# Local transformer as one pipeline per layer, and linear attention's spread in bf16

**Profiler page.** How to read it: one execution, slowest core, us unless ns; L and a number is a source line. 1 busy time by engine, 2 the same in 40 slices (tenths; PEclk the granted TensorE clock), 3 DMA queues, 4 the chain that set the end, 5 groups by cost and what they waited for, 6 DMA issues and landing times. The chain is left out here.

```text
span 3068.7 us, 55194 instructions
## 1 busy us (share of the span) xinstructions
PE 2687.8 (88%) x21248; PEld 1681.8 (55%) x21268; DVE 2044.1 (67%) x4287; ACT 1582.1 (52%) x3097; POOL 1094.2 (36%) x800
## 2 busy tenths in 40 slices
PE   8985899989799799999999799788877898877898
PEld 4552455566676566666666466465643344333565
DVE  5668999945644555546664666365547999997654
ACT  4334788862523444444554556265547667643422
POOL 3201000001143344434443445054326778764400
PEclk9995899989899899999999899998999999999899
DMA  1000000001130200000000000000013434431000
GB/s 56 1 4 1 2 3 3 3 2 62 46 95 22 86 1 1 1 1 1 1 1 1 29 1 1 1 1 1 1 45 117 144 132 145 145 135 64 1 1 14
DMA packets 34228, 105.41 MB, mean 34 GB/s; under 512 B 3456, under 2 KB 14592, under 8 KB 33200
## 3 DMA queue, kind: packets, MB, share of 16 engines
q1 hardware_dynamic: 31952, 97.69, 9.3%
q0 software_dynamic: 2016, 4.19, 0.4%
HBM read 94.01 MB, written 7.86 MB: 33 GB/s over the span
## 5 line engine op out<-in xcount | busy, mean ns | idle before, releaser
L2121 POOL TENSOR_TENSOR many_probs<-many_probs,many_rinv 128x2048 f32<-128x2048 f32 (+7 forms) x128 | 269.6, 2106 | 358.5 <-DVE many_rinv L2161 358.5
L1101 DVE TENSOR_REDUCE heads_halfmax<-heads_qmajor 128x1 f32<-128x512 f32 x512 | 316.5, 683 | 32.7 <-PE heads_qmajor L962 29.3
L3509 DVE TENSOR_TENSOR_SCAN stream_state<-stream_decay,stream_state 128x512 f32<-128x512 f32 x256 | 306.9, 1237 | 0.8 <-ACT stream_decay L3341 0.5
L1066 ACT ACTIVATE weights<-heads_kmajor 128x1024 f32<-128x1024 f32 x256 | 259.3, 1026 | 71.8 <-PE heads_kmajor L974 66.4
L2090 ACT ACTIVATE many_probs<-many_score,many_negmax 128x1024 f32<-128x1024 f32 (+7 forms) x256 | 187.4, 737 | 173.2 <-DVE many_negmax L2145 173.2
L2145 DVE TENSOR_REDUCE many_negmax<-many_score 128x1 f32<-128x1024 f32 (+7 forms) x256 | 184.5, 752 | 106.0 <-PE many_score L2019 104.3
L3179 PE MATMUL stream_yacc<-stream_state,ident 128*128 128x512 f32 x512 | 249.1, 614 | 0.4 <-POOL stream_state L3471 0.4
L3341 ACT ACTIVATE stream_decay<-weights,mamba_negA 128x512 f32<-128x512 f32 x256 | 173.0, 689 | 112.5 <-DVE stream_state L3509 111.3
L3471 POOL TENSOR_TENSOR stream_state<-XN,stream_state 128x1024 f32<-128x1024 f32 x85 | 200.2, 2359 | 81.6 <-DVE stream_state L3509 81.3
L2027 PE MATMUL many_ring<-ident,many_probs 128*128 128x128 f32 x1152 | 174.6, 279 | 23.4 <-POOL many_probs L2121 6.5
L3500 DVE TENSOR_TENSOR stream_state<-stream_bspread,stream_du 128x1024 f32<-128x1024 f32 x128 | 153.8, 1202 | 46.6 <-POOL stream_du L3447 38.6
(11 more groups left out here) (590 smaller groups left out, 6009.0 us busy)
## 6 DMA issues: line engine op xcount, KB each, us to landing
XN<-mamba_crows SPq DMA_DIRECT2D x85, 512.0 KB, 3.7
stream_crow<-mamba_crows SPq DMA_DIRECT2D x43, 512.0 KB, 3.7
weights<-in_w_dram SPq DMA_DIRECT2D x1, 6148.0 KB, 17.8
weights<-in_w_dram SPq DMA_DIRECT2D x1, 4274.0 KB, 12.9
weights<-in_w_dram SPq DMA_DIRECT2D x1, 3296.0 KB, 10.8
swiglu_pairs<-swiglu_fetched SPq DMA_DIRECT2D x1, 2310.0 KB, 10.5
weights<-in_w_dram SPq DMA_DIRECT2D x1, 2112.0 KB, 8.1
swiglu_fetched<-swiglu_pairs SPq DMA_DIRECT2D x4, 528.0 KB, 7.3
```

The costliest lines, as they stand in the source:

```text
L1066: nc.scalar.activation(probs_of(k).rearrange("p (a n) -> p a n", a=2), kmajor[:, at:at + 2, :], ACT.Exp, scale=SC).then_inc(exp_done, 1)
L1101: nc.vector.tensor_reduce(halfmax[:, g % 2, at, h % 2:h % 2 + 1], qmajor[:, (2 * n + j) % 3, :], AX, ALU.max).then_inc(max_done, 1)
L2121: nc.gpsimd.tensor_tensor(pair, pair, rinv[:, n % 4, :].unsqueeze(2).broadcast_to([P, 2, wide]), ALU.mult).then_inc(norm_done, 1)
L3509: nc.vector.tensor_tensor_scan(h[:, part(half)], decay[:, (2 * g + half) % DECAYS, :], h[:, part(half)], 0.0 if half == 0 else h[:, BANK - ...
```

**Old kernel.**

- median of 3 runs: 3070.49 us
- the profiled execution's own time: 3070.49 us
- its span, first to last instruction: 3068.7 us
- PE busy: 2687.8 us (88%)
- DVE busy: 2044.1 us (67%)
- ACT busy: 1582.1 us (52%)
- POOL busy: 1094.2 us (36%)
- mean granted clock of PE: 0.941 of full speed
- linear attention, its phase: about 20 to 209 us
- local transformer, layers: 1701.3 to 1979.7 and 1979.7 to the mlp's end

**Computes.**

```python
def _layer(x, ...):
    h = shift_token(x)                      # channels 64..127 come from the token before
    q, k, v = split(h @ wqkv)               # 8 heads of 64
    q = l2norm(q) * qs; k = l2norm(k) * ksc
    q, k = rotary_xpos(q, k)                # q*cos*scale + rotate_half(q)*sin*scale; k with 1/scale
    o = local_attention(q, k, v)            # windows of 64, each looks at itself and the one before
    x = x + o @ wo
    h = shift_token(x)
    ...                                     # layer norm, a * gelu(g), x + h @ w2 + b2
```

**Modification.** One phase `local_layer` per layer takes the place of `rotary_scale_phase`, `rotary_qkv` and `local_attention` of both batches. Its steps run from n = -4; the tile that is projected is two tiles ahead of the one whose scores are made, across the border of the batches. The score banks go from four to two, those of the q/k projection from four to two, and v, the output projection and their adds share one bank; cosine and sine parts lie in Y and HT, and q is kept for three tiles. Square root and reciprocal become one power on POOL, and the table scaling runs inside the phase. In the linear attention the inverse norms are split into three bf16 parts (high, middle, low) that stand on 3 x 16 rows of one moving tile, so that one bf16 matmul over 96 rows gives the spread; the copies of the three parts are made by POOL, ACT and DVE. The spread lags 13 steps in place of 12, the output projection 15 in place of 13, and the second mix goes to another bank.

Linear attention:

```diff
+    SPREAD_LAG, PROJECT_LAG = 13, 15
-        select = ph.sb("select", [P, 16, DH])
+        select = ph.sb("select", [96, 16, DH], BF16)
-        wide = ph.sb("wide", [P, 2, BANK])
+        wide = ph.sb("wide", [96, 2, BANK], BF16)
...
             def spread(b, u):
                 half, c = u // 8, u % 8
                 if c == 0:
-                    pe.wait_ge(wide_done, 4 * (2 * b + half + 1))
+                    for r in range(3):
+                        pe.wait_ge(stacked[r], 4 * (2 * b + half + 1))
...
+            def stack_middle(b, half):
+                act.wait_ge(split_done, 4 * (2 * b + half) + 2)
+                for j in range(4):
+                    nc.scalar.activation(wide[32:48, half, j * P:(j + 1) * P], rest[32 * j:32 * j + 16, half, :],
+                                         ACT.Copy).then_inc(stacked[1], 1)
...
+                if g in (TPB - 1, 2 * TPB - 1):
+                    for half in range(2):
+                        i = 2 * (g // TPB) + half
+                        pool.wait_ge(norm_done, i + 1)
+                        for j in range(4):
+                            nc.gpsimd.tensor_copy(wide[0:16, half, j * P:(j + 1) * P],
+                                                  norm[32 * j:32 * j + 16, half, :]).then_inc(stacked[0], 1)
+                            pool.wait_ge(stacked[0], 4 * i + j + 1)
...
+                nc.vector.tensor_copy(high[:, half, :], norm[:, half, :]).then_inc(split_done, 1)
+                dve.wait_ge(split_done, at + 1)
+                nc.vector.tensor_tensor(rest[:, half, :], norm[:, half, :], high[:, half, :],
+                                        ALU.subtract).then_inc(split_done, 1)
+                dve.wait_ge(split_done, at + 2)
+                nc.vector.tensor_copy(middle[:, half, :], rest[:, half, :]).then_inc(split_done, 1)
+                dve.wait_ge(split_done, at + 3)
+                nc.vector.tensor_tensor(low[:, half, :], rest[:, half, :], middle[:, half, :],
+                                        ALU.subtract).then_inc(split_done, 1)
```

```diff
+def local_layer(nc, m, w, l, Z, tables, qT, kT, v, bands):
+    N, LEAD = 2 * NT, 2
...
+        STEPS = range(-2 * LEAD, N + 5)
+        def tile_of(n):
+            return n // 2 + LEAD
...
+            def project_qk(q):
...
+                if q >= 1:
+                    pe.wait_ge(sq_done, 2 * q)
+                    pe.wait_ge(cs_done, 3 * q)
...
+            def turn_qk(q):
+                for k in range(2):
+                    to = claim("Q", q, k)
+                    pe.wait_ge((addq_done, kn_done)[k], q + 1)
...
             def scores(n):
...
+                pe.wait_ge(act_kept, kept_by_act("Q", g, 1))
+                if n == 0:
+                    pe.wait_ge(rows_kept, 1)
+                else:
+                    pe.wait_ge(exp_done, 4 * n)
...
+            def rotate(q):
+                pool.wait_ge(cs_done, 3 * q + 3)
...
+                if q >= 1:
+                    for k, added in enumerate((addq_done, addk_done)):
+                        nc.gpsimd.tensor_tensor(rotated[:, q % 3, k, :], cospart[:, q % 2, k, :], sinpart[:, q % 2, k, :],
+                                                ALU.add).then_inc(added, 1)
+                pool.wait_ge(clamp_done, 2 * q + 2)
+                nc.gpsimd.tensor_tensor(norms[:, q, :], sumsq[:, q % 2, :], m.neghalf[:], ALU.pow).then_inc(norm_done, 1)
...
+            for n in STEPS:
+                q = tile_of(n)
+                if n % 2 == 0:
+                    if 0 <= q - 1 < NT:
+                        rotate(q - 1)
+                    if 0 <= n - 1 < N:
+                        scale_probs(n - 1)
+                else:
+                    if 0 <= n - 1 < N:
+                        scale_probs(n - 1)
```

**Effect.** The edit saved 1.0% of the run time.

The changed kernel takes 3042.58 us in the median of 4 runs (3034.78 to 3045.19), against 3070.68 us for the kernel before in runs on the same chip: a ratio of 0.9899, 95% interval 0.9887 to 0.9912, so 1.0% faster. I had said 3034 us, with a range of 2996 to 3052.

A forecast was written before the change was run, and what follows sets the result against it. TensorE was taken to bound attention and linear attention, VectorE the projection, with 51 us per layer of filling, draining and tables. The spread's 17.5 us and the pipeline's 18.9 make 36.4 off 3070.5: 3034 us, range 2996 to 3052.

The forecast's parts named there:

- The spread: Linear attention: 32 f32 spreads become bf16, 20.5 us less on TensorE, minus 3 us of stalls, worth 17.5 us.
- GpSimd's chain sets the tile: Local layers' steady tile: the path through GpSimd, with a power of 3.4 us, makes a tile cost 11.7 us.
- Upper: 0.20 per column: Upper bound for GpSimd's 128x16 power: 0.20 + 16 x 0.20 = 3.4 us, the value taken; lower bound 1.01.
- a power below 2.4 us: Cheap-power rival, local layers: TensorE bounds the tile at 10.6 us, 28.1 and 25.8 us saved, 3007 us; chance 0.27.
- The first scores: Start of a local layer: first scores at about 22 us after its begin, the second at 26.7.
- Fourteen intervals of 11.7: Local layer from score 1 to score 29: 14 intervals of 11.7 us, 163.8 us, to 190.5.
- I leave the sum as it is: TensorE's clock in the pipeline: idle stretches might make it fall again and again; nothing was added to the sum.
- The tail: End of a local layer: 14.2 us from the last scores, at 200, to the layer's end at 214.2.
- In between, a power of 2.5 to 3.1 us: Rival on GpSimd's power in the local layers: tile 10.8 to 11.4 us, time 3010 to 3026 us; chance 0.14.
- the dear power: The forecast's own case, GpSimd's power of 3.4 us in the local layers: time 3028 to 3042 us; chance 0.43.
- The slower-than-before rival: Local layers: exponential loop and VectorE's rotary work run serially, tile 13.6 us, 3087 us; over 3077 has chance 0.06.
- threshold of 13.0 us a tile: Local layers: the change loses once a tile costs over 11.7 + 36.4 / 28 = 13.0 us.

The follow-up runs named there:

- the spread alone: Kernel before with only the new linear attention (bf16 spread), local layers as they were: 3055.22 us, ratio 0.9942.
- three kernels that lengthen or shorten only this chain: Changed kernel with only GpSimd's power altered: an extra 128x4 power 3075.84 us, the power in two halves 3026.99, cut to four columns 3027.89.
- the split power: Changed kernel with the power in two halves, k's columns ahead of its product, q's behind scale_probs: 3026.99 us, ratio 0.9838.
- one more power: Changed kernel with an extra 128x4 power into a spare buffer ahead of the real one: 3075.84 us, ratio 1.0007.
- idle matmuls in four tiles: Changed kernel with 12 idle matmuls ahead of TensorE's wait for k's rotated tile, in each local layer's first four tiles: 3039.37 us, ratio 0.9891.

**Why the prediction was right, point by point.**

- **The spread**, 20.5 less 3 us of stalls. Right: 16.5 us in the trace, 17.8 by the ratio of the spread alone. The wait that I had priced at 2 us measured 2.11. What I hadn't priced is that TensorE's clock fell behind it: two of the output products that take 1.05 us took 1.50 and 1.92.
- **GpSimd's chain sets the tile.** Right, and shown by three kernels that lengthen or shorten only this chain. The term was mis-sized: "Upper: 0.20 per column", the bound that I took, gave 3.4 us and a tile of 11.7; measured were 2.91 and 11.39. Four columns alone could not tell a start from a slope. By the Trainium skill's "GPSIMD Engine Reference", section 3.1, the prediction estimated 1.04 us; the trace's 2.91 shows that the rule doesn't hold for a power.
- **That a power below 2.4 us would leave TensorE as the bound.** Right in kind: at 1.64 us in the chain no steady wait is left. The price of that case was 28 and 26 us saved in the two layers; with the split power it is 16 and 18 against the trace of before, since TensorE's tile is 10.91 and not 10.65, the fifth scores came at 43.1 us in the first layer and 39.8 in the second and not at 39, and the layer's end stood 15.9 us behind the last scores and not 14.2.
- **The first scores** at 22 and 26.7 us: measured 21.9 and 26.7 in the first layer, 22.6 and 27.4 in the second, with a power that was 0.49 us shorter than I had counted.
- **Fourteen intervals of 11.7**, 163.8 us: measured 164.6 and 163.6, by errors that cancel. The steady tile is 0.3 shorter (4.3 us), but the first four intervals are 3.6 us (second layer 2.5) longer than steady ones, and the batch border 1.6. Two steps failed here. I put the second batch's input transposes (1.0 us in the fourth interval) and its doubled value projection at nothing, though my own cheap-power case counts 1.3 us for the first. And "I leave the sum as it is" about the clock was a wrong reading: I judged the pipeline by the mlp's 0.97 and by the 9% of idle time of its steady part, while the earlier trace rows has 0.84 for the projection stage, where TensorE idles for 19%. The changed kernel's first 70 us of a layer run at 0.85. Its price is small, though: 0.9 to 1.8 us ahead of the second layer's first scores and 1.2 us in the first layer's third interval.
- **The tail**, "I count its groups through to 14.2": measured 15.9, in both layers. It is the old value of the earlier trace rows; the last steps are a chain of waits and no TensorE backlog.
- **The mlp between the layers** took 1.0 us more at the same waits, with more of it at half clock. I had nothing for it.

**How much of it was luck.** The power came out at 2.91 us. That is the case "In between, a power of 2.5 to 3.1 us", to which I gave 3010 to 3026 us and a chance of 0.14; the time, 3042.58, is that of the dear power, 3028 to 3042, just past its upper end. With the measured power and nothing else changed my own sum says 0.49 us less in fourteen intervals and in the first scores of two layers, 15 us, so 3019 and not 3034. Against that stood some 23 us that I had not counted. The trace has about 10 of them in each layer (in the first one 3.6 in the first four intervals, 2.5 of small latencies in fourteen tiles, 1.6 at the batch border, 1.7 in the tail), 1.0 in the mlp, 1.0 in linear attention and 1.1 outside the span. So the point was only 8.6 us too low because two errors in opposite directions met.

The slower-than-before rival, a serial loop with tiles of 13.6 us, did not show: the inverse sums and maxima came in time in every steady tile. Its threshold of 13.0 us a tile was too high: with one more power the tile is 12.37, and the gain is gone. The same working from what was measured, 11.39 + 31 / 28, gives 12.5.

**What to carry to other kernels.**

When stages are fused into one pipeline, write out the loop of each engine from one step to the same step again; the engine with the longest chain of ordered work sets the tile, even at 81% busy. Then look at what in that chain is needed only later: half of one instruction, moved behind the next job, was worth 16 to 19 us, over half of the whole change. And a pipeline's fill is a place of its own: its waits can bring the clock down, but half clock costs time only where no other engine's chain is longer, and idle matmuls cost their own time where there is no wait to hide them in. When a step gets shorter, compare with the kernel that has all the other edits: its neighbour may have grown.

**What was unexpected of the hardware.**

A power on GpSimd costs by the column: 128x4 1.01 us, 128x8 1.64 us, 128x16 2.91 us, a straight line of 0.158 us per column over 0.37, where the products and additions on 128x512 take 1.04 to 1.27 us for 512 columns. The time ahead of the local layers differs between executions of the same code: the first layer begins at 1681.66 us in the kernel with idle matmuls in four tiles and at 1689.63 in the split one, though both have the changed kernel's code up to there. The runs of one kernel are apart by as much (the spread alone: 3048.3 to 3059.6 us; the kernel before: 3068.2 to 3078.3), so an edit worth 2 or 3 us is seen in a trace's steps and not in the medians of four or five runs.
